# A state-space scan: the causal triangle moved from TensorE's sums to B times C, and two PSUM banks given new work

## The chip, the cores and the metric

The kernel runs on 8 cores of one Trainium2 chip. Each core runs the same program; all cores compute the first recurrence and the scan for all 8 batches, and each takes one batch (its own) from the second recurrence on. The metric is the device time of the slowest core in microseconds. Before the change it is 821.46 us, the median of 3 runs (821.01 to 821.93).

## The reference, cut to what matters

The program is a stack of blocks with residuals (gated recurrence, scan, recurrence, experts, attention, experts, quantised layers and more). The change is in the first attention-like block alone, a selective state-space scan over chunks of 128 tokens. The input holds 8 sequences of 512 tokens with 128 features. For each sequence the block projects the normalised input to z, x (256 features in 8 heads of 32), B and C (16 states each) and a step dt per head, runs a causal convolution of 4 taps and a Silu over x, B and C, and then the scan, which is, per head with rate a < 0:

```
h[t] = exp(dt[t] * a) * h[t-1] + dt[t] * B[t] x[t]      # state, 16 x 32
y[t] = C[t] . h[t] + D * x[t]
```

In chunks of 128 tokens this becomes, with cum the running sum of dt * a within a chunk:

```
y[t] = sum over s <= t of exp(cum[t] - cum[s]) * (C[t] . B[s]) * dt[s] x[s]      # own products
     + exp(cum[t]) * C[t] . H                                                    # from the chunks before
     + D * x[t]
H    = exp(total) * H + sum over s of exp(total - cum[s]) dt[s] B[s] x[s]
```

The restriction s <= t is the triangle of which this document speaks. A layer norm over y, a gate and an output projection follow.

## The kernel before, in words

`mamba_scan` works on 8 batches (the 8 sequences) of 4 chunks; one program text per engine, put in order by hand, with semaphores between engines. In iteration c of batch b each engine runs its share of chunk c's end and of chunk c + 1's beginning, and between them a part of the next batch's projections and convolution. A first pass (b = -1) computes the rates for all chunks and the first batch's projections; the last batch has no projections beside it.

TensorE, in order, in iteration c: `chunk_front` of chunk c + 1 turns x and B to tokens and forms B times C for all pairs of tokens, into one PSUM bank (lines 1885 to 1893). `chunk_differences` of chunk c + 1 forms cum[t] - cum[s] for 8 heads in banks 0 and 1: in each bank a product with `nsel` (L1901), a product of the identity with `mask` that adds -1e30 where s > t (L1902), and four products with `sel` (L1905). `chunk_turn` of chunk c - 1 turns y back to tokens (L1933). `chunk_back` of chunk c forms the part from the state (L1918), the state's sums (L1919) and the own products (L1926), sixteen weight loads of 32 columns. Then projections of the next batch (L1873): two after chunk 0 (`PROJECTED`), one after chunk 1, none after chunk 2, two after chunk 3; then the next batch's first front, and two more projections. In the last iteration of a batch the differences are those of the next batch's first chunk.

ScalarE copies the turned x and B to SBUF (`chunk_inputs`, L2018), takes the exponent of the differences into `Eb` (`chunk_decay`, L2025), starts the convolution's taps (L2003, L2008) and, at the end of a batch, runs four Silu's (L2046 to L2051) that the next batch's first front waits for, then two for z (L2057).

VectorE, in iteration c: `finish` of the chunk before (y = turned part + state's part, L2241, or L2243 in chunk 0), `advance` (state's part times exp(cum), L2219; new state, L2221 or L2223), `skip` (D times x, plus own products, into `yT`, L2231, two instructions), `mix` of chunk c + 1 (`Eb` times B times C, 128x1024, L2206), in chunk 3 `measure` (layer norm statistics of four chunks, L2249 and L2252), and the convolution's other taps (`other_tap`, L2191; `TAPPED`: three after chunk 0, two after chunk 1, one after chunk 2). After the batch comes the mix of the next batch's chunk 0, and two products with z (L2280).

GpSimd weighs the copied x twice per chunk (L2077, L2078), fades the state (L2084) and runs three taps per batch for which ScalarE scaled the inputs (L2090).

Waits and banks around the change: a front may write its bank when the mix of two chunks before has read it (`mixed`), as fronts use banks 2 and 3 by turns. Own products write columns 0 to 255 of bank 4, y's turn writes columns 256 to 511 of it, and own products wait for `y_used`, that is for the finish of the chunk before. The projections use banks 6 and 7 by turns and wait, through `p1_dve`, until VectorE's taps have read what the bank held: the projection after chunk 3 waits for the tap after chunk 2. ScalarE's third Silu waits for that tap as well.

Of the kernel before, what the change touches and what calls it, by code (L numbers as in the profile page):

```python
# [76 lines left out]
def fused_macaron_kernel(nc, x_in, w_in, e_in, s_in, q_in, own_in, out):  # L77


    with ExitStack() as ctx:  # L80
        def sb(name, shape, dt=F32):
            return ctx.enter_context(nc.sbuf_tensor(name, shape, dt))
# [9 lines left out]
        def w(name, rows=P):  # L92
# [12 lines left out]
        load_inputs(env, x_in, w_in, own_in)  # L105
        own = dict(env, NT=TPG, X=sb("own_X", [P, TPG, D]), XN=sb("own_XN", [P, TPG, D]),
                   XT=sb("own_XT", [P, TPG * P]), MV=sb("own_MV", [P, TPG, 2]))


        tgate_rnn(env, "r0", weights=True)  # L110
        mamba(env)
        own.update(attention_tiles(own, ctx), WE=sb("WE", [P, E_COLS]), experts_landed=ctx.enter_context(nc.semaphore("experts_landed")))
        tgate_rnn(env, "r1", own)
# [1608 lines left out]
def mamba_scan(env):  # L1722
# [4 lines left out]
    with ExitStack() as ctx:  # L1727
        sb, sem = phase(nc, ctx, "ms")
        sel = sb("sel", [P, MH * P], BF16)
        nsel = sb("nsel", [P, MH * P], BF16)  # L1730
        mask = sb("mask", [P, 4, P], BF16)
        yT = sb("yT", [P, DI])
# [28 lines left out]
        cs_cleared, cum_cleared, logged = sem("cs_cleared"), sem("cum_cleared"), sem("logged")  # L1761
        weights_ready, rest_copied = sem("weights"), sem("rest_copied")
        slanded = sem("slanded")
        prep = sem("prep")
# [48 lines left out]
        def _(pe):  # L1813
# [42 lines left out]
            def sums_copied():  # L1856
                pe.wait_ge(prep, 3)
                pe.wait_ge(cum_copied, 1)
                pe.wait_ge(cum_cleared, 1)
# [16 lines left out]
            def chunk_front(b, u, c):  # L1876

                ci = b * 4 + c
                p = c % 2
                cols = slice(c * P, (c + 1) * P)  # L1880
                if c == 0:
                    pe.wait_ge(conv_ready, b * 4 + 4)

                if ci == 0:

                    pe.wait_ge(rest_copied, 3)

                pe.wait_ge(mixed, ci + 1)
                T = banks[2 + p]
                for m in range(2):  # L1890
                    pe.transpose(T[:, m * P:(m + 1) * P], xc[:, u, m, cols], w("ident"))
                pe.transpose(T[:, DI:DI + 16], BT[:, u, cols], w("ident", 16)[:, 0:16])
                pe.matmul(T[:, DI + 16:DI + 16 + P], BT[:, u, cols], CT[:, u, cols], start=True, stop=True).then_inc(turned, 1)

            def chunk_differences(ci):


                pe.wait_ge(decay, ci + 1)
                cum = cumT[:, bass.ds(ci * P, P)]
                for q in range(2):  # L1900
                    pe.matmul(banks[q], cum, nsel[:, q * 512:(q + 1) * 512], start=True, stop=False)  # L1901
                    pe.matmul(banks[q], idb[:, :], mask[:, :, :].rearrange("p a b -> p (a b)"), start=False, stop=False)  # L1902
                    for h in range(4):
                        k = 4 * q + h
                        mm = pe.matmul(banks[q][:, h * P:(h + 1) * P], sel[:, k * P:(k + 1) * P], cum, start=False, stop=(h == 3))  # L1905
                mm.then_inc(diff, 1)

            def chunk_back(b, u, c):
# [12 lines left out]

                pe.wait_ge(y_used, ci + 2)
                pe.wait_ge(mixed, ci + 3)
# [5 lines left out]
            def chunk_turn(ci):  # L1929

                pe.wait_ge(skipped, (ci + 1) * 2)
                for m in range(2):
                    mm = pe.transpose(banks[4][:, DI + m * P:DI + (m + 1) * P], yT[:, m * P:(m + 1) * P], w("ident"))  # L1933
                mm.then_inc(y_sums, 1)
# [26 lines left out]
        def _(act):  # L1961
# [15 lines left out]
            def decays():  # L1977
# [5 lines left out]

                act.wait_ge(prep, 3)

# [25 lines left out]
            def chunk_inputs(ci):  # L2011
# [4 lines left out]
                if ci >= 2:  # L2016
                    act.wait_ge(intra, ci - 1)
                act.activation(xt[:, p, :], banks[2 + p][:, 0:DI + 16], ACT.Copy).then_inc(xt_ready, 1)  # L2018

# [100 lines left out]
        def _(dve):  # L2120
# [11 lines left out]
            def rates():  # L2132
# [4 lines left out]
                dve.tensor_copy(idb[:, :], w("ident"))  # L2137
                dve.tensor_copy(mask[:, :, :], w("negT").unsqueeze(1).to_broadcast([P, 4, P])).then_inc(prep, 1)
                dve.memset(cs, 0.0).then_inc(cs_cleared, 1)
# [42 lines left out]
            def other_tap(b, v, k, j):  # L2182
# [11 lines left out]
                if j == DCONV - 1:  # L2194
                    dve.wait_ge(taps, b * 6 + 3 * k + 3)
                    dve.sem_inc(p1_dve, 1)

            def mix(b, c):
                ci = b * 4 + c
                p = c % 2  # L2200
                dve.wait_ge(decay, ci + 2)
                bcs = banks[2 + p][:, DI + 16:DI + 16 + P].unsqueeze(1).to_broadcast([P, MH, P])


                dve.wait_ge(xt_ready, ci + 1)
                dve.tensor_tensor(Eb[:, p, :, :], Eb[:, p, :, :], bcs, ALU.mult).then_inc(mixed, 1)  # L2206

# [26 lines left out]
            def finish(ci):  # L2234

                b, c = divmod(ci, TPG)
                own = banks[4][:, DI:2 * DI]
                dve.wait_ge(y_sums, ci + 1)
# [15 lines left out]
            def one(b, u, scan, proj):  # L2254
                v = 1 - u
                for c in range(TPG):
# [8 lines left out]
                    if scan and c < TPG - 1:  # L2265
                        mix(b, c + 1)
                    if scan and c == TPG - 1:

                        measure(max(b * 4 - 1, 0), TPG if b else TPG - 1)
                    if proj and scan:  # L2270
# [15 lines left out]
            finish(G * TPG - 1)  # L2286
            measure(G * TPG - 1, 1)

# [242 lines left out]
```

## Time and profile before

| | |
|---|---|
| median of 3 runs | 821.46 us (821.01 to 821.93) |
| profiled execution, its own time | 818.15 us |
| its span on the slowest core (core 6) | 816.4 us; cores 812.6 to 816.4 us |
| TensorE busy | 639.2 us, 78% of the span, 3615 products |
| VectorE busy | 530.0 us, 65% |
| ScalarE busy | 355.3 us, 44% |
| GpSimd busy | 206.7 us, 25% |
| granted TensorE clock, mean of core 6 | 0.881 |

Times inside the span are counted from its first instruction. A timeline row has the start, the duration, the engine, the line of the kernel, the operation, its output and inputs by the program's names (`XN` stands for `Eb` too, which lies in it; `PS` is PSUM), the shape and how many instructions it holds; in brackets what the engine waited for just before. PE is TensorE, PEld its weight load, DVE VectorE, ACT ScalarE, POOL GpSimd. Products of TensorE are pipelined: the distance between two starts says more than the length of one.

### The profile page before, as it was taken

The numbers are of one execution on the slowest core, as the hardware profiler recorded it, in microseconds if no ns is written. First come the engines' busy times: TensorE is split into PE (matmuls) and PEld (weight loads), VectorE is DVE, ScalarE is ACT, GpSimd is POOL, SyncE is SP. The second block draws the span as 40 slices with busy tenths as digits, with TensorE's granted clock in tenths as the row PEclk, the third lists the DMA queues.
The fourth block names the chain that finished last, engine by engine and source line by source line (L and its number), as shares of the span: only waits on it lengthen the run. The fifth ranks groups of instructions, "written<-read, shape, count | busy, mean of one in ns | idle before, by whom it ended". The sixth has DMA issues, their size and how long they took to land. (4 is left out here: it accounts for less than half of the span.)

```text
span 816.4 us, 10811 instructions; the slowest of 8 cores (812.6 to 816.4 us)
## 1 busy us (share of the span) xinstructions
PE 639.2 (78%) x3615; PEld 382.6 (47%) x3649; DVE 530.0 (65%) x1447; ACT 355.3 (44%) x590; POOL 206.7 (25%) x289
## 2 busy tenths in 40 slices
PE   0899677999999996999799796898495524677975
PEld 0786354545544453677687362222253312443443
DVE  5466884778777777353497568882676767647623
ACT  1454346676666663332354332267231243132451
POOL 0300223434334442344662141000011302200000
PEclk9999777999999998899899796699697656578998
DMA  9100000000000000000300000200000000002000
GB/s 264 61 1 1 0 26 1 1 1 2 1 1 2 1 1 1 1 2 1 104 1 0 0 1 20 50 2 1 0 1 1 0 0 1 0 6 63 3 1 13
DMA packets 5727, 13.06 MB, mean 16 GB/s; under 512 B 1352, under 2 KB 4264, under 8 KB 5288
## 3 DMA queue, kind: packets, MB, share of 16 engines
q1 hardware_dynamic: 5240, 9.38, 4.0%
q10 hardware_dynamic: 432, 2.99, 1.1%
q8 instruction: 29, 0.48, 0.3%
q14 instruction: 26, 0.21, 0.1%
HBM read 9.25 MB, written 0.26 MB: 12 GB/s over the span
## 5 line engine op out<-in xcount | busy, mean ns | idle before, releaser
L1623 DVE TENSOR_REDUCE a_mx<-PS 128x1 f32<-128x512 f32 (+3 forms) x128 | 67.6, 583 | 21.0 <-PE PS L1453 12.6
L1563 ACT ACTIVATE a_Pb<-PS 128x1024 f32<-128x1024 f32 (+3 forms) x64 | 52.8, 866 | 58.4 <-PE PS L1488 29.6
L1873 PE MATMUL PS<-XT,W 128*128 128x512 f32 (+1 forms) x112 | 61.6, 662 | 0.0
L458 ACT ACTIVATE r_gates<-PS,W 128x256 f32<-128x256 f32 x96 | 41.0, 475 | 46.8 <-PE PS L415 44.7
L2206 DVE TENSOR_TENSOR XN<-XN,PS 128x1024 f32<-128x1024 f32 x32 | 38.7, 1211 | 20.6 <-ACT ms_xt L2018 18.0
L409 PE MATMUL PS<-XT,W 128*128 128x256 f32 x192 | 49.6, 396 | 1.6 <-DMA own_slot<-own 1.6
L415 PE MATMUL PS<-r_c,W 128*128 128x256 f32 x192 | 47.8, 386 | 0.0
L1451 PE MATMUL PS<-Ks,Qs 128*128 128x512 bf16 (+3 forms) x120 | 42.0, 394 | 6.5 <-DVE a_mx L1623 4.0
L2025 ACT ACTIVATE XN<-PS 128x1024 f32<-128x1024 f32 x32 | 33.0, 1030 | 24.8 <-PE PS L1905 24.7
L409 PEld LDWEIGHTS PS<-XT,W 128*128 128x128 f32 x192 | 37.9, 199 | 7.7 <-DMA own_slot<-own 2.0
L415 PEld LDWEIGHTS PS<-r_c,W 128*128 128x128 f32 x192 | 36.7, 196 | 4.8
L319 DVE SCALAR_TENSOR_TENSOR X<-PS,X 128x512 f32<-128x512 f32 x16 | 11.0, 690 | 42.2 <-PE PS L304 38.7
L1486 PE MATMUL PS<-Qs,Ks 128*128 128x512 bf16 (+3 forms) x123 | 33.9, 351 | 5.5 <-DMA Qs<-a_mT 3.6
L2077 POOL TENSOR_TENSOR ms_xw<-ms_xt,mb_ws 128x256 f32<-128x256 f32 x32 | 19.7, 615 | 66.3 <-ACT ms_xt L2018 66.3
L526 DVE TENSOR_TENSOR r_tmp<-r_gates,r_c 128x256 f32<-128x256 f32 x32 | 17.7, 552 | 29.0 <-ACT r_gates L458 28.5
L2191 DVE SCALAR_TENSOR_TENSOR ms_acc<-PS,W,ms_acc 48x511 f32<-48x511 f32 (+5 forms) x48 | 35.3, 736 | 1.0
L289 PE MATMUL PS<-W,own_XN 128*128 128x128 f32 x28 | 9.4, 468 | 32.0 <-DVE own_XN L261 27.3
L1451 PEld LDWEIGHTS PS<-Ks,Qs 128*128 128x128 bf16 x128 | 12.4, 102 | 41.2 <-DVE a_mx L1623 31.3
L396 PE MATMUL PS<-W,XN 128*128 128x128 f32 x64 | 11.2, 311 | 26.1 <-DVE XN L367 26.1
L2415 PE MATMUL PS<-mo_nT,W 128*128 128x512 f32 x64 | 31.0, 630 | 0.1
L2380 POOL TENSOR_TENSOR mo_gy<-mo_gt,mo_nT 128x512 f32<-128x512 f32 x16 | 20.4, 1273 | 39.0 <-ACT mo_gt L2362 39.0
L1502 PE MATMUL PS<-a_Pb,Va 128*32 128x512 f32 (+3 forms) x256 | 29.0, 525 | 0.4 <-ACT a_Pb L1563 0.4
(407 smaller groups left out, 1569.5 us busy)
## 6 DMA issues: line engine op xcount, KB each, us to landing
W<-w ACTq DMA_DIRECT2D x1, 1900.0 KB, 17.2
W<-w SPq DMA_DIRECT2D x1, 1900.0 KB, 21.1
WE<-e SPq DMA_DIRECT2D x1, 1536.0 KB, 7.5
X<-x SPq DMA_DIRECT2D x2, 512.0 KB, 9.0
X<-x ACTq DMA_DIRECT2D x2, 512.0 KB, 9.2
Qs<-a_qparts SPq DMA_DIRECT2D x12, 80.0 KB
Ks<-a_kparts SPq DMA_DIRECT2D x12, 80.0 KB
r_w_raw<-q SPq DMA_DIRECT2D x1, 560.0 KB, 7.9
```

Of the source, the lines that this page charges most:

```text
L409: pe.matmul(banks[3 * h_ + k][:, 0:HALF], w(wx), rows, start=True, stop=False)
L415: pe.matmul(banks[3 * h_ + k][:, 0:HALF], w(u), c[:, h_, :], start=False, stop=True).then_inc(sums_ready, 1)
L458: act.activation(gates[:, h_, k, :], banks[3 * h_ + k][:, 0:HALF], fn, bias=w(b)).then_inc(gate_ready, 1)
L1451: mm = pe.matmul(bank[:, 0:cols], Qs[:, h, qt * P:(qt + 1) * P], Ks[:, h, 0:cols], start=True, stop=not causal)
L1486: mm = pe.matmul(bank[:, q0:N], Ks[:, h, kt * P:(kt + 1) * P], Qs[:, h, q0:N], start=True, stop=not causal)
L1563: act.activation(Pb[:, kt % 2, 2 * pair:2 * pair + 2, q0:N], PS[:, 2 * pair:2 * pair + 2, q0:N], ACT.Exp).then_inc(exped, 1)
L1623: take(kind, n, lambda bank: dve.tensor_reduce(mx[:, g % 2, qt * JH + j:qt * JH + j + 1], bank[:, 0:cols], AX_X, ALU.max))
L1873: pe.matmul(banks[6 + (7 * v + k) % 2][0:rows, :], env["W"][:, a:a + rows], XT[:, bass.ds(b * N, N)], start=True, stop=True).then_inc(p1_f ...
L2025: act.activation(Eb[:, ci % 2, :, :].rearrange("p (q h) t -> p q (h t)", q=2), PS[:, 0:2, :], ACT.Exp).then_inc(decay, 1)
L2191: dve.scalar_tensor_tensor(acc[0:rows, i, j:N], bank[0:rows, 0:N - j], w("convw", rows)[:, i * DCONV + 3 - j:i * DCONV + 4 - j], acc[0:row ...
L2206: dve.tensor_tensor(Eb[:, p, :, :], Eb[:, p, :, :], bcs, ALU.mult).then_inc(mixed, 1)
L2415: mm = pe.matmul(banks[2 + m], env["W"][:, a:a + P], nT[:, u, k, :], start=(k == 0), stop=(k == 1))
```

## The change

The products with `mask` are gone, and with them the making of `mask`. The triangle of ones (`tri`) is now multiplied by VectorE with B times C, 128x128 from PSUM into a new SBUF tile `bct`, one instruction at the start of each mix. The mix itself becomes a scalar_tensor_tensor: it takes the smaller of `Eb` and 1 (where s > t the exponent is now of a positive number, which may be large) and multiplies by `bct`, repeated over the 8 heads; both inputs lie in SBUF. All fronts use bank 2, and wait for the triangle of the chunk before (`triangled`). y is turned into bank 3; the wait for `y_used` goes from own products to the turn, and own products wait for the skip of the chunk before, which reads bank 4. `measure` moves from iteration 3 to iteration 2, and covers chunks up to the second of its batch; after the last batch it covers two chunks instead of one. The tiles of the core's own batch are made after the scan instead of before it.

```diff
-        mask = sb("mask", [P, 4, P], BF16)
+        bct = sb("bct", [P, 2, P])
...
+        triangled = sem("triangled")
...
             def chunk_front(b, u, c):
...
-                pe.wait_ge(mixed, ci + 1)
-                T = banks[2 + p]
+                pe.wait_ge(triangled, ci)
+                T = banks[2]
...
                     pe.matmul(banks[q], cum, nsel[:, q * 512:(q + 1) * 512], start=True, stop=False)
-                    pe.matmul(banks[q], idb[:, :], mask[:, :, :].rearrange("p a b -> p (a b)"), start=False, stop=False)
...
             def chunk_back(b, u, c):
...
-                pe.wait_ge(y_used, ci + 2)
+                pe.wait_ge(skipped, ci * 2)
                 pe.wait_ge(mixed, ci + 3)
...
             def chunk_turn(ci):
                 pe.wait_ge(skipped, (ci + 1) * 2)
+                pe.wait_ge(y_used, ci + 2)
                 for m in range(2):
-                    mm = pe.transpose(banks[4][:, DI + m * P:DI + (m + 1) * P], yT[:, m * P:(m + 1) * P], w("ident"))
+                    mm = pe.transpose(banks[3][:, m * P:(m + 1) * P], yT[:, m * P:(m + 1) * P], w("ident"))
...
-                act.activation(xt[:, p, :], banks[2 + p][:, 0:DI + 16], ACT.Copy).then_inc(xt_ready, 1)
+                act.activation(xt[:, p, :], banks[2][:, 0:DI + 16], ACT.Copy).then_inc(xt_ready, 1)
...
-                dve.tensor_copy(mask[:, :, :], w("negT").unsqueeze(1).to_broadcast([P, 4, P])).then_inc(prep, 1)
...
+            def triangle(ci):
+
+                p = ci % 2
+                dve.wait_ge(xt_ready, ci + 1)
+                dve.tensor_tensor(bct[:, p, :], banks[2][:, DI + 16:DI + 16 + P], w("tri"), ALU.mult).then_inc(triangled, 1)
+
             def mix(b, c):
                 ci = b * 4 + c
                 p = c % 2
+                triangle(ci)
                 dve.wait_ge(decay, ci + 2)
-                bcs = banks[2 + p][:, DI + 16:DI + 16 + P].unsqueeze(1).to_broadcast([P, MH, P])
-
-
-                dve.wait_ge(xt_ready, ci + 1)
-                dve.tensor_tensor(Eb[:, p, :, :], Eb[:, p, :, :], bcs, ALU.mult).then_inc(mixed, 1)
+
+
+                dve.wait_ge(triangled, ci + 1)
+                dve.scalar_tensor_tensor(Eb[:, p, :, :], Eb[:, p, :, :], 1.0, bct[:, p, :].unsqueeze(1).to_broadcast([P, MH, P]),
+                                         ALU.min, ALU.mult).then_inc(mixed, 1)
...
             def finish(ci):
-                own = banks[4][:, DI:2 * DI]
+                own = banks[3][:, 0:DI]
...
                     if scan and c < TPG - 1:
                         mix(b, c + 1)
-                    if scan and c == TPG - 1:
-
-                        measure(max(b * 4 - 1, 0), TPG if b else TPG - 1)
+                    if scan and c == TPG - 2:
+
+                        measure(max(b * 4 - 2, 0), TPG if b else TPG - 2)
                     if proj and scan:
                         for k, j in TAPPED[c]:
                             other_tap(b + 1, v, k, j)
...
-            measure(G * TPG - 1, 1)
+            measure(G * TPG - 2, 2)
```

## Rows read from the trace of the kernel before

**Rows 1.** Windows view: the scan, and one microsecond of its first batch; columns: engines' busy us.

```profile
133.66:322.30 188.64, 174.45 (x1306) 91.84 (x1322) 142.91 (x306) 116.12 (x166) 75.94 (x109) 0.99 0.00 1
...
135.00:136.00 1.00, 1.00 (x2) 0.48 (x3) 0.63 (x1) 0.27 (x1) 0.59 (x2) 0.50 0.00 0
```

**Rows 2.** Waits view of one batch (205.92 to 229.59): us in total, times, longest.

```profile
PEld PS L1891 <- ACT ms_xc L2051: 2.6, 2, 1.3
...
PEld PS L1926 <- DVE mb_Y L2241: 1.5, 2, 1.0
```

**Rows 3.** Timeline of ScalarE, two batches: start us, us, engine, line, operation.

```profile
205.25 0.61 ACT L2051 ACTIVATE ms_xc<-ms_acc 128x512 f32<-128x512 f32 x1
...
228.92 0.61 ACT L2051 ACTIVATE ms_xc<-ms_acc 128x512 f32<-128x512 f32 x1
```

**Rows 4.** Timeline of TensorE in the same batch.

```profile
209.61 0.38 PE L1902 MATMUL PS<-ms_mask,mb_idb 128*128 128x512 bf16 x1 [0.16 <-issue]
...
209.82 0.39 PE L1905 MATMUL PS<-mb_cumT,ms_sel 128*128 128x128 bf16 x4
...
211.02 0.60 PE L1919 MATMUL PS<-ms_xw,ms_xt 128*16 128x256 f32 x2
...
212.18 2.12 PE L1873 MATMUL PS<-XT,W 128*48 128x512 f32 x4
...
217.19 0.39 PE L1919 MATMUL PS<-ms_xw,ms_xt 128*16 128x256 f32 x1
...
218.16 1.12 PE L1873 MATMUL PS<-XT,W 128*128 128x512 f32 x2
...
219.12 0.38 PE L1891 MATMUL PS<-W,ms_xc 128*128 128x128 f32 x2
...
227.14 1.99 PE L1873 MATMUL PS<-XT,W 128*128 128x512 f32 x4
```

**Rows 5.** Timeline of VectorE in the same batch.

```profile
214.44 2.29 DVE L2191 SCALAR_TENSOR_TENSOR ms_acc<-PS,W,ms_acc 48x511 f32<-48x511 f32 x3
...
219.02 1.20 DVE L2206 TENSOR_TENSOR XN<-XN,PS 128x1024 f32<-128x1024 f32 x1
...
224.01 1.20 DVE L2206 TENSOR_TENSOR XN<-XN,PS 128x1024 f32<-128x1024 f32 x1
...
225.14 0.73 DVE L2191 SCALAR_TENSOR_TENSOR ms_acc<-PS,W,ms_acc 128x509 f32<-128x509 f32 x1
...
226.09 0.42 DVE L2241 TENSOR_TENSOR mb_Y<-PS,ms_t 128x256 f32<-128x256 f32 x1 [0.21 <-DVE ms_acc L2191]
```

**Rows 6.** Timeline of GpSimd in the same batch.

```profile
224.30 0.61 POOL L2084 TENSOR_TENSOR ms_Hd<-ms_H,mb_etot 16x256 f32<-16x256 f32 x1
```

**Rows 7.** Timelines of GpSimd and of VectorE in the second recurrence.

```profile
416.24 1.27 POOL L491 TENSOR_TENSOR own_XT<-own_XT,r_masked 128x512 f32<-128x512 f32 x1
...
416.56 1.24 DVE L526 TENSOR_TENSOR r_tmp<-r_gates,r_c 128x256 f32<-128x256 f32 x1 [0.34 <-ACT r_gates L458]
```

**Rows 8.** Instructions of line L526: duration ns least, median, most.

```profile
L526 DVE TENSOR_TENSOR r_tmp<-r_gates,r_c x32: 414/426/1247, 29.8 to 446.8; 128x256 f32<-128x256 f32 x32
```

**Rows 9.** Groups of VectorE by line and form: busy us, mean ns.

```profile
L1028 DVE SCALAR_TENSOR_TENSOR r_w_t<-r_w_v,r_w_magic 128x1120 f32<-128x1120 f32 x1 | 1.3, 1319 | 0.0
...
L1636 DVE TENSOR_TENSOR a_at<-PS,a_rs 128x128 f32<-128x128 f32 x8 | 2.3, 292 | 0.3
```

**Rows 10.** Timelines of VectorE and TensorE ahead of the scan's loop.

```profile
103.47 3.81 DVE L2138 CAST ms_mask<-W 128x512 bf16<-128x512 f32 x1
...
113.58 0.42 DVE L2144 TENSOR_TENSOR mb_Y<-PS,W 128x256 f32<-128x256 f32 x1
...
110.30 2.74 PE L1819 MATMUL PS<-W,XT 128*128 128x8 f32 x24
```

**Rows 11.** Timeline of VectorE at the end of the scan.

```profile
319.13 1.38 DVE L2249 BATCH_NORM_STATS2 ms_st<-mb_Y 128x6 f32<-128x256 f32 x4
...
320.84 0.39 DVE L2241 TENSOR_TENSOR mb_Y<-PS,ms_t 128x256 f32<-128x256 f32 x1
```

More of the change, by code:

```diff
@@ L105, in fused_macaron_kernel @@
         load_inputs(env, x_in, w_in, own_in)
+        tgate_rnn(env, "r0", weights=True)
+        mamba(env)
         own = dict(env, NT=TPG, X=sb("own_X", [P, TPG, D]), XN=sb("own_XN", [P, TPG, D]),
                    XT=sb("own_XT", [P, TPG * P]), MV=sb("own_MV", [P, TPG, 2]))
-        tgate_rnn(env, "r0", weights=True)
-        mamba(env)
         own.update(attention_tiles(own, ctx), WE=sb("WE", [P, E_COLS]), experts_landed=ctx.enter_context(nc.semaphore("experts_landed")))
@@ L1856, in sums_copied @@
             def sums_copied():
-                pe.wait_ge(prep, 3)
+                pe.wait_ge(prep, 2)
                 pe.wait_ge(cum_copied, 1)
@@ L1878, in chunk_front @@
                 ci = b * 4 + c
-                p = c % 2
                 cols = slice(c * P, (c + 1) * P)
@@ L1982, in decays @@
                 act.activation(ry, rt, ACT.Exp).then_inc(act_done, 1)
-                act.wait_ge(prep, 3)
+                act.wait_ge(prep, 2)
             def copy_sums():
```

## The prediction

> **What bounds the kernel now.** I read the busy page by stages first (the windows view), then the waits of one steady batch, then that batch engine by engine in time. The scan is 188.6 us of the 816.4 us span, and in it TensorE is busy for 174.5 us, VectorE for 142.9 [rows 1]. Its batches repeat: the last Silu of a batch's front starts at 205.25 and at 228.92, a period of 23.67 us [rows 3]. Two things end waits on TensorE's critical order: its weight loads stand 2.6 us for that Silu (L2051) and 1.5 us, in two waits, for the final addition L2241 [rows 2]. So TensorE sets the pace, ScalarE's Silu chain closes the loop at the batch's end, and VectorE has some 5 us of room per batch. The question is whether that room is enough for what the change gives to VectorE.
>
> All sums below are in the times of the profiled execution (818.15 us, of which 816.4 are the span); it lies 3.31 us under the 821.46 us median, and I carry the difference in time to the median.
>
> **Part 1: the mask products.** A mask product takes 0.21 us from its start to that of the next product (209.61 to 209.82) [rows 4]. Two go per chunk: 0.43 us per chunk of TensorE, 13.7 us in 32 chunks. That is the most this part can give.
>
> **Part 2: own products without the wait for y.** In chunk 0 of a batch the state product starts at 211.02 and the next projection at 212.18, 1.16 us; in chunk 1, where own products aren't held, it is 217.19 to 218.16, 0.97 us [rows 4]. So the wait costs 0.19 us in chunk 0. The other one, in chunk 3, lies beside ScalarE's Silu chain, on which TensorE then waits anyway: worth nothing. Moving y's turn to bank 3 costs no instruction.
>
> By these, TensorE reaches the projection of chunk 1 (218.16) earlier by 0.43 + 0.19 + 0.43 = 1.05 us.
>
> **Part 3: the triangle.** VectorE gets one more 128x128 operation per chunk, out of PSUM. The nearest row is 0.29 us [rows 9]; with the wait for its own result (about 0.04) I take 0.33. TensorE's front of a chunk now waits for the triangle of the chunk before, since both use bank 2. That triangle stands behind the skip of two chunks before, which waits for own products. Where two projections lie between (chunk 0 to 1) there is time. Where one lies between there isn't: VectorE's mix starts 1.83 us after the state product (217.19 to 219.02) [rows 4, 5], so the triangle would be done 2.16 us after it, while the front could start 1.93 us after it (219.12) [rows 4].
>
> VectorE isn't as early as TensorE, moreover. Its mix of chunk 1 follows a decay that only one mask product pair precedes, 0.43 us. From the taps behind that mix: 214.44 - 0.43 + 2.29 = 216.30, then 0.2 to the next instruction and 0.42 for the finish (the pause and length seen at 226.09), so the next addition starts at 216.96 [rows 5], 0.18 us behind the 1.05 that TensorE won. The triangle stands at 219.02 - 0.87 = 218.15 and ends at 218.48; the front of chunk 3, at 219.12 before, starts at 218.5: 0.62 earlier instead of 1.05. With that chunk's own mask products gone it is again 1.05, and the mix of chunk 3 would start at 224.01 - 1.03 + 0.33 = 223.3.
>
> **Part 4: the mix from SBUF.** The old mix took 1.20 us for 1024 columns with one operand in PSUM [rows 5]. The new one has two float32 operands in SBUF. The nearest row is a scalar_tensor_tensor of two SBUF float32 operands, 1120 columns in 1319 ns [rows 9]: by columns 1.21, at most 1.32. I take 1.21, no change. The Trainium skill (Vector Engine (DVE) Microarchitecture Reference, "7. Points that are easy to get wrong") says that this instruction with two SBUF sources that are not bf16 runs at half throughput; the row speaks against it, and it is a rival below.
>
> Two SBUF operands have another price. In the second recurrence VectorE's L526, 0.43 us by its median [rows 8], took 1.24 when it was issued at 416.56 while GpSimd ran a tensor_tensor from 416.24 to 417.51: it got through only 0.14 us before GpSimd's end [rows 7]. In the batch, GpSimd works without a pause from the weighing of chunk 3 through the fade L2084 (224.30, 0.61 us) into the later taps [rows 6]. Moved by 1.06 with TensorE, the fade spans 223.24 to 223.85, and the mix of chunk 3 arrives at 223.3, inside it. Bounds: nothing (start 223.3), or until GpSimd's first pause, behind the next tap, at about 224.8. I take the fade's end less 0.14, 223.71, since in rows 7 the waiting VectorE was let in ahead of GpSimd's end.
>
> **Part 5: measure moved.** Four statistics and four aggregates hold VectorE for 1.71 us (319.13 to 320.84) [rows 11]. Before, they stood behind the skip of chunk 3, in VectorE's idle time before the next batch's mix. Now they stand in chunk 2 between the mix and the last tap L2191 (225.14) [rows 5]. The projection at 227.14 [rows 4] overwrites the bank that this tap reads, and waits for it; before it came 1.2 us behind it. After: 223.71 + 1.13 (mix to next start) + 1.71 + 0.73 = 227.3, and 0.2 more until the projections may start. They and their end take 1.8 to 2.0 us [rows 4], so the next front starts at 229.3 against 229.6. A batch gains 0.27 us, not 1.48: VectorE takes most of it back, and ScalarE's chain, earlier by over a microsecond, is no longer last. First batch: its measure covers two rows, so it gains about 1.3.
>
> **Before the loop.** The mask's cast, 3.81 us at 103.47, goes. The next row that matters, 113.58, then can't start before the raw rates, whose products end at 113.04 [rows 10]: at most 0.5 us, I take 0.45 (0 if the clearing of cs is held as that cast was). The first chunk's mask products save 0.43, as ScalarE waits for it. Together 0.9.
>
> **Last batch.** It has no projections to cover triangles: the fronts of chunks 2 and 3 wait, about 0.4 and 0.75 us more than the products save; and measure there holds VectorE before the last advance, with one statistic more at the end, 0.8 us. I take +1.7 (1.5 to 2.0).
>
> **Sum.** -0.9 - 1.3 - 6 x 0.27 + 1.7 = -2.1 us: 816.0 for the profiled execution, 819.4 for the median. Its own range is 817.5 to 821.
>
> **Rivals.**
> - *The mix gets in at once.* Start 223.3, 0.42 us earlier per batch: -0.9 - 1.3 - 6 x 0.67 + 1.5 = -4.7, 816.8. For it: GpSimd's spans are rough, and a few tenths' shift takes the mix out of the fade. Against: GpSimd has no gap there.
> - *The mix is shut out until GpSimd pauses* (slower). Place: mix of chunk 3; from about half a microsecond of shutting out, the batch is longer than before. Start 224.8 gives a front at 230.4, +0.8 per batch: -0.9 + 0.2 + 6 x 0.8 + 1.9 = +6, 827.5. Rows 7 show only a GpSimd instruction with a pause after it, so nothing excludes this.
> - *TensorE's clock falls.* TensorE now idles about 2 us, twice per batch or nearly, at the end of each batch. After the idle before the first batch the granted clock was 0.50 of full, 1.2 GHz (135 to 136) [rows 1]. If that came in every batch, two projections (1.99 us for their records) [rows 4] would take about as long again: +1.6 x 6 on top, 829.5. Against: the scan as a whole has 0.99, its idle times now being under 0.6 us.
> - *The mix at half rate*: 1.21 us more in each of three mixes on VectorE's path, some 3.3 us per batch and 25 over the scan, 846. By the skill's rule named above the time would be this. The 1319 ns row is twice as fast as that.
> - *The change does nothing*: own products then wait as long for something else, and the masks' time goes into triangle waits in all chunks: 821.5.
>
> **Chances.** Forecast 0.47, gets in at once 0.20, shut out 0.18, clock 0.06, nothing 0.06, half rate 0.03. About 0.2% (1.6 us) is what a measurement tells from no change. The forecast lies just beyond that bound: of its 0.47, 0.27 is faster and 0.19 the same. With the rivals: faster 0.47, same 0.25, slower 0.28. Range: 815.5, below the first rival, to 829, which takes in the shutting out and about half of the clock case.
>
> **What would show it.** The period between L2051's starts: 23.4 as forecast, 23.0 at once, 24.5 shut out. Triangle rows of 0.29 us, mix rows of 1.2 except for chunk 3's, 1.6. TensorE's front of chunk 3 waiting some 0.4 us for the triangle, and the projection of chunk 3 waiting for the tap L2191, behind bn_stats. GpSimd's later taps later by a microsecond. The prediction fails if ScalarE's Silu still releases the front, if mixes other than chunk 3's are long, or if the granted clock in the scan falls below 0.95.

## The result: 2.55% slower, and the profile after

The changed kernel takes 841.96 us (median of 4 runs, 840.1 to 844.62), the kernel before beside it 821.24 (4 runs, 820.39 to 821.93): a ratio of 1.0255, 95% interval 1.0223 to 1.0287. The forecast was 819.4, with a range up to 829. The profiled execution took 844.62 us, with a span of 842.8 on its slowest core, 6; below, all rows of after are of that core unless another is named.

The windows view first (columns as in [rows 1]): the scan, and then three stretches of one batch.

```profile
132.46:346.00 213.54, 183.68 (x1242) 95.07 (x1259) 158.38 (x333) 117.44 (x168) 89.45 (x109) 0.87 0.00 1
207.00:208.60 1.60, 0.19 (x5) 0.06 (x5) 1.60 (x2) 1.59 (x2) 1.46 (x2) 1.00 0.00 0
209.20:210.90 1.70, 0.02 (x3) 0.00 (x0) 1.56 (x7) 0.24 (x2) 0.17 (x1) 1.00 0.00 0
212.00:218.00 6.00, 6.00 (x12) 2.76 (x11) 3.02 (x6) 1.59 (x3) 2.17 (x2) 0.50 0.00 0
```

The scan of [rows 1] took 188.64 us at a mean granted clock of 0.99; this one takes 213.54 at 0.87. The 24.9 us more are nearly all of the 26.4 by which the spans differ. Within a batch TensorE twice has next to nothing to do (0.19 us of 1.60, then 0.02 of 1.70), and behind that it runs six microseconds at 0.50, which is 1.2 GHz.

The timeline of TensorE in that batch and in the next says what it waits for (start us, us, engine, line, operation, and in brackets the idle time and who ended it):

```profile
208.58 0.64 PE L1925 MATMUL PS<-XN,ms_xdt 128*32 128x128 f32 x16 [1.41 <-DVE XN L2211]
210.90 2.98 PE L1874 MATMUL PS<-XT,W 128*128 128x512 f32 x4 [1.68 <-DVEq L2195]
...
215.07 3.71 PE L1874 MATMUL PS<-XT,W 128*128 128x512 f32 x4
...
228.51 0.44 PE L1891 MATMUL PS<-W,ms_xc 128*128 128x128 f32 x2 [0.25 <-DVE ms_bct L2201]
...
236.16 0.65 PE L1925 MATMUL PS<-XN,ms_xdt 128*32 128x128 f32 x16 [1.41 <-DVE XN L2211]
238.48 3.25 PE L1874 MATMUL PS<-XT,W 128*128 128x512 f32 x4 [1.68 <-DVEq L2195]
```

Own products of chunk 3 (L1925) wait 1.41 us for the mix L2211, the projections (L1874) 1.68 for the semaphore that VectorE raises behind its last tap (L2195). In [rows 4] these projections came at 227.14 without a wait and took 1.99 us; now they take 2.98 and 3.25. The timelines of VectorE and GpSimd in the same batch show why the tap is late:

```profile
228.57 1.23 DVE L2211 SCALAR_TENSOR_TENSOR XN<-XN,ms_bct 128x1024 f32<-128x1024 f32 x1
...
233.03 0.27 DVE L2201 TENSOR_TENSOR ms_bct<-PS,W 128x128 f32<-128x128 f32 x1
233.41 2.60 DVE L2211 SCALAR_TENSOR_TENSOR XN<-XN,ms_bct 128x1024 f32<-128x1024 f32 x1
235.93 1.39 DVE L2255 BATCH_NORM_STATS2 ms_st<-mb_Y 128x6 f32<-128x256 f32 x4
237.36 0.38 DVE L2258 BATCH_NORM_AGGREGATE mb_YMV<-ms_st 128x2 f32<-128x6 f32 x4
237.65 0.71 DVE L2190 SCALAR_TENSOR_TENSOR ms_acc<-PS,W,ms_acc 128x509 f32<-128x509 f32 x1
...
232.70 0.62 POOL L2078 TENSOR_TENSOR ms_xdt<-ms_xt,mb_dt 128x256 f32<-128x256 f32 x1
233.28 0.60 POOL L2084 TENSOR_TENSOR ms_Hd<-ms_H,mb_etot 16x256 f32<-16x256 f32 x1
233.85 1.08 POOL L2090 TENSOR_TENSOR ms_acc<-ms_acc,XN 128x510 f32<-128x510 f32 x1
235.07 1.89 POOL L2090 TENSOR_TENSOR ms_acc<-ms_acc,ms_shifted 128x509 f32<-128x509 f32 x1
```

The mix of chunk 2 takes 1.23 us, that of chunk 3 2.60. It is issued at 233.41, inside GpSimd's fade (233.28), isn't let in at the fade's end, and works from about 236.01 - 1.23 = 234.78, shortly before the tap behind the fade ends (234.93); GpSimd's next tap then takes 1.89 instead of 1.08. After the mix come 1.7 us of statistics, and only then the tap. In [rows 5] mix and tap started at 224.01 and 225.14, 1.13 us apart; now it is 4.24.

For what follows, "a batch" is the time from the start of the mix of chunk 1 to that of the next batch's, and "the mixes" the time from the start of the first mix to that of the last of 32. Both are read on all 8 cores of a profiled execution. Before: 23.65 to 23.68 us per batch, the mixes 180.8 to 181.7. After: 25.7 to 28.9 per batch, the mixes 199.3 to 205.9. The first batch is left out of the figures per batch, as its front is another. On the chips of the experiments some cores of most runs, of the kernel before too, took 15 to 20 us longer outside the scan at a lower clock, so whole times there are read only where it is said, and the mixes carry the verdicts.

### The profile page after: what moved, and what is told of

Its sections match the earlier page's. It is cut to its first block and busy times, and to the rows that moved or that the text cites. A ratio compares the mean times of both kernels' runs of the same rounds, so it can differ in the third digit from the quotient of the medians.

```text
span 842.8 us, 10750 instructions; the slowest of 8 cores (832.2 to 842.8 us)
## 1 busy us (share of the span) xinstructions
PE 651.1 (77%) x3551; PEld 388.6 (46%) x3585; DVE 543.7 (65%) x1478; ACT 356.1 (42%) x590; POOL 219.9 (26%) x289
## 5 line engine op out<-in xcount | busy, mean ns | idle before, releaser
L1874 PE MATMUL PS<-XT,W 128*128 128x512 f32 (+1 forms) x112 | 77.8, 817 | 11.0 <-DVEq L2195 11.0
L1623 DVE TENSOR_REDUCE a_mx<-PS 128x1 f32<-128x512 f32 (+3 forms) x128 | 67.9, 583 | 22.3 <-PE PS L1453 13.9
L2211 DVE SCALAR_TENSOR_TENSOR XN<-XN,ms_bct 128x1024 f32<-128x1024 f32 x32 | 48.3, 1508 | 5.2 <-ACT XN L2025 2.4
L1451 PE MATMUL PS<-Ks,Qs 128*128 128x512 bf16 (+3 forms) x120 | 44.4, 414 | 6.0 <-DVE a_mx L1623 3.2
L1874 PEld LDWEIGHTS PS<-XT,W 128*128 128x128 f32 (+1 forms) x112 | 22.2, 229 | 38.1 <-issue 24.5
L1486 PE MATMUL PS<-Qs,Ks 128*128 128x512 bf16 (+3 forms) x123 | 35.7, 366 | 4.8 <-DMA Qs<-a_mT 3.5
L1925 PE MATMUL PS<-XN,ms_xdt 128*32 128x128 f32 x512 | 30.3, 285 | 8.3 <-DVE XN L2211 8.3
L526 DVE TENSOR_TENSOR r_tmp<-r_gates,r_c 128x256 f32<-128x256 f32 x32 | 17.6, 551 | 28.5 <-ACT r_gates L458 28.0
## 6 DMA issues: line engine op xcount, KB each, us to landing
W<-w SPq DMA_DIRECT2D x1, 1900.0 KB, 20.5
```

The lines of the kernel that those rows point to most:

```text
L1451: mm = pe.matmul(bank[:, 0:cols], Qs[:, h, qt * P:(qt + 1) * P], Ks[:, h, 0:cols], start=True, stop=not causal)
L1486: mm = pe.matmul(bank[:, q0:N], Ks[:, h, kt * P:(kt + 1) * P], Qs[:, h, q0:N], start=True, stop=not causal)
L1623: take(kind, n, lambda bank: dve.tensor_reduce(mx[:, g % 2, qt * JH + j:qt * JH + j + 1], bank[:, 0:cols], AX_X, ALU.max))
L1874: pe.matmul(banks[6 + (7 * v + k) % 2][0:rows, :], env["W"][:, a:a + rows], XT[:, bass.ds(b * N, N)], start=True, stop=True).then_inc(p1_f ...
L2211: dve.scalar_tensor_tensor(Eb[:, p, :, :], Eb[:, p, :, :], 1.0, bct[:, p, :].unsqueeze(1).to_broadcast([P, MH, P]), ALU.min, ALU.mult).the ...
```

## Experiments

Theory A: the last tap of a batch is put off by two things, by GpSimd (which shuts out a mix that reads SBUF twice) and by the moved statistics; TensorE stands idle for it and is then granted the lower clock, which costs at least as much as the waits.

**The statistics put back** (the changed kernel, `measure` in iteration 3 again).

```diff
-                    if scan and c == TPG - 2:
-                        measure(max(b * 4 - 2, 0), TPG if b else TPG - 2)
+                    if scan and c == TPG - 1:
+                        measure(max(b * 4 - 1, 0), TPG if b else TPG - 1)
...
-            measure(G * TPG - 2, 2)
+            measure(G * TPG - 1, 1)
```

> The changed kernel with one part undone: the statistics (measure) stand again in iteration 3, behind the skip, as in the kernel before. Theory A, the chain: chunk 3's mix is shut out by GpSimd (2.60 us instead of 1.23), measure (1.7 us) stands between it and the last tap, the next projection waits for that tap, TensorE idles some 3 us in all and then runs at half clock. With measure back the tap ends 1.7 us earlier, the projection starts right behind the own products, TensorE's longest idle time is 1.4 us, the granted clock stays at 1.00 and a batch takes about 22.8 us (before 23.67): 813 to 817 us. Mix rows of chunk 3 stay at 2.6 us. Theory B, the clock falls because the scan now gives TensorE less work (mask products gone) or because fronts wait for triangles: the clock falls here too, a batch takes over 25 us, 830 us or more.

Measured: 834.07 us median, 817.61 at best; the mixes 175.7 us on six cores, 180.2 and 181.4 on two. The mixes of chunk 3 still take up to 2.6 us, yet 35 of 48 batches last 22.6 us, a microsecond less than before; 13 last 24.2, although the clock was expected to hold. TensorE's rows of two batches of core 0:

```profile
197.45 0.64 PE L1925 MATMUL PS<-XN,ms_xdt 128*32 128x128 f32 x16 [1.37 <-DVE XN L2211]
198.07 1.98 PE L1874 MATMUL PS<-XT,W 128*128 128x512 f32 x4
...
220.03 0.65 PE L1925 MATMUL PS<-XN,ms_xdt 128*32 128x128 f32 x16 [1.37 <-DVE XN L2211]
220.65 3.46 PE L1874 MATMUL PS<-XT,W 128*128 128x512 f32 x4
...
196.00:200.00 4.00, 2.63 (x22) 1.33 (x22) 3.68 (x8) 3.87 (x6) 2.10 (x2) 1.00 0.00 0
221.00:225.00 4.00, 4.00 (x10) 1.55 (x8) 3.13 (x13) 2.21 (x4) 0.00 (x0) 0.57 0.02 4
```

The same idle time, the same products: 1.98 us at a granted clock of 1.00, 3.46 where it falls (0.57 over that stretch). The wait for the tap is gone in both. So the shut-out alone leaves most of the gain where the clock holds; what it costs is read below, against the kernel with both undone.

**TensorE kept busy** (the changed kernel with products of constants, which nothing reads, in its two idle times).

```diff
+                if c == TPG - 1 and b < G - 1:
+                    pe.wait_ge(triangled, ci + 1)
+                    filler(10)
                 pe.wait_ge(mixed, ci + 3)
...
+                    if scan and proj and c == TPG - 1:
+                        filler(14)
```

> The changed kernel with all its waits, plus idle products on TensorE (10 of 128x256 bf16 ahead of the own products of chunk 3, 14 ahead of the projections of chunk 3, into a bank that is free then), so that it isn't idle there. Theory A: the waits stay (mix of chunk 3 at 2.6 us, projection behind the tap), the clock stays at 1.00, and a batch takes about 24.4 us: 826 to 830 us, so that some 13 us of the loss of 21 are the clock's and the rest the waits'. Theory B (the clock has nothing to do with these idle times, or the longer batch is the waits' alone): 840 us or more.

Measured: 841.84 us median, 825.6 at best; the mixes 185.3 to 185.4 us on six cores (187.9 on two, whose first batch began at the lower clock). All 48 batches take 24.28 to 24.31 us, with mixes of chunk 3 of 2.6 us. Windows view and TensorE, core 0:

```profile
134.60:320.00 185.40, 176.64 (x1384) 99.61 (x1399) 153.70 (x319) 115.76 (x163) 89.36 (x109) 0.99 0.00 1
...
225.14 1.27 PE L1933 MATMUL PS<-ms_sel,mb_idb 128*128 128x256 bf16 x10
226.53 0.64 PE L1928 MATMUL PS<-XN,ms_xdt 128*32 128x128 f32 x16
227.11 1.70 PE L1933 MATMUL PS<-ms_sel,mb_idb 128*128 128x256 bf16 x14
228.95 1.98 PE L1874 MATMUL PS<-XT,W 128*128 128x512 f32 x4
```

Useless work makes the scan faster: with nothing else changed the clock stays at 2.4 GHz, and the mixes take 13.9 to 20.5 us less than in the changed kernel (185.4 against 199.3 to 205.9). What is left against before, 4.6 us, is not the price of the waits alone but that price less what the missing mask products give back; the seventh experiment tells the two apart.

**GpSimd made to wait** (the changed kernel, GpSimd's later taps held until the mix of chunk 3 has ended).

```diff
+                    if scan and proj and c == TPG - 2:
+                        pool.wait_ge(mixed, b * 4 + 6)
                     if proj:
                         for j in ((), (1,), (2, 3), ())[c]:
                             later_tap(b + 1, j)
```

> The changed kernel with one wait added on GpSimd: its two later taps of a batch start only when the mix of chunk 3 is done, so that behind the fade there is a pause. Theory A (VectorE is let in only where GpSimd pauses): the mix of chunk 3 takes 1.2 to 1.8 us instead of 2.6, the tap and the projection come 0.8 to 1.4 us earlier; 821 to 835 us, by whether the clock still falls with an idle time of 1.7 us ahead of the projection. Rival (the mix is slow there for another reason, as two SBUF operands and no GpSimd): mix rows stay at 2.6 us and the time at 840.

Measured: 846.55 us median (the kernel before beside it 839.01), over the 821 to 835 expected; the mixes 186.7 to 186.8 us on seven cores and 187.8 on one, against 199.3 to 205.9 in the changed kernel. Instructions of the mix's line (duration ns least, median, most; first and last start), GpSimd's fade and the mix of chunk 3, and TensorE in two batches of core 0:

```profile
L2213 DVE SCALAR_TENSOR_TENSOR XN<-XN,ms_bct x32: 1224/1227/1568, 134.4 to 321.1; 128x1024 f32<-128x1024 f32 x32
...
198.32 0.60 POOL L2084 TENSOR_TENSOR ms_Hd<-ms_H,mb_etot 16x256 f32<-16x256 f32 x1
...
198.45 1.56 DVE L2213 SCALAR_TENSOR_TENSOR XN<-XN,ms_bct 128x1024 f32<-128x1024 f32 x1
...
200.16 0.65 PE L1925 MATMUL PS<-XN,ms_xdt 128*32 128x128 f32 x16 [0.37 <-DVE XN L2213]
202.49 3.49 PE L1874 MATMUL PS<-XT,W 128*128 128x512 f32 x4 [1.68 <-DVEq L2197]
...
224.92 0.65 PE L1925 MATMUL PS<-XN,ms_xdt 128*32 128x128 f32 x16 [0.37 <-DVE XN L2213]
227.25 1.98 PE L1874 MATMUL PS<-XT,W 128*128 128x512 f32 x4 [1.69 <-DVEq L2197]
```

With the pause, no mix takes over 1.57 us. The mix is issued 0.13 us into the fade, as in the changed kernel, but is now let in at the fade's end: it works from 200.01 - 1.23 = 198.78, and the fade ends at 198.92. So most of the shut-out is gone, and with it a microsecond of idle time. The wait for the tap, 1.68, stays, as the statistics are still ahead of it. 17 of 48 batches take 23.25 us; in the others the clock falls (24.6 to 27.8).

**The triangle in PSUM** (the kernel before without mask products; the triangle is put on B times C in place, in alternating banks, and the mix reads it there, so it has one SBUF operand; banks of y and place of the statistics as before).

```diff
-                    pe.matmul(banks[q], idb[:, :], mask[:, :, :].rearrange("p a b -> p (a b)"), start=False, stop=False)
...
-                dve.tensor_tensor(Eb[:, p, :, :], Eb[:, p, :, :], bcs, ALU.mult).then_inc(mixed, 1)
+                dve.tensor_tensor(banks[2 + p][:, DI + 16:DI + 16 + P], banks[2 + p][:, DI + 16:DI + 16 + P], w("tri"), ALU.mult).then_inc(triangled, 1)
+                dve.wait_ge(decay, ci + 2)
+                dve.wait_ge(triangled, ci + 1)
+                dve.scalar_tensor_tensor(Eb[:, p, :, :], Eb[:, p, :, :], 1.0, banks[2 + p][:, DI + 16:DI + 16 + P].unsqueeze(1).to_broadcast([P, MH, P]),
+                                         ALU.min, ALU.mult).then_inc(mixed, 1)
```

> The kernel before with one part of the change done alone, and without its second SBUF operand: mask products gone, VectorE multiplies the triangle in place in PSUM, and the mix reads B times C from PSUM as before; fronts use banks 2 and 3 by turns, own products still wait for the final addition, measure stays. Theory A: no mix is shut out, TensorE does 0.43 us less per chunk, VectorE 0.33 us more, nothing stands ahead of the last tap: about 1 us per batch gained, 810 to 815 us. Theory B (less work on TensorE lets the clock fall, or VectorE's added work is what costs): 821 us or more.

Measured: 826.67 us median, 809.6 at best (the kernel before 839.01 and 835.52); the mixes 171.6 to 171.7 us on seven cores, 174.0 on one. Every mix takes 1.22 us (core 0), and a batch 22.5 to 22.6:

```profile
L2203 DVE SCALAR_TENSOR_TENSOR XN<-XN,PS x32: 1220/1221/1222, 132.7 to 304.4; 128x1024 f32<-128x1024 f32 x32
```

So the triangle in place of the mask products is worth 9 us where nothing shuts the mix out.

**The statistics moved alone** (the kernel before, with the first diff above the other way round).

> The kernel before, with only the statistics of Y moved from iteration 3 of a batch to iteration 2, ahead of VectorE's last tap; masks, mixing and banks stay. It asks whether that part alone makes the batches longer. Read from the time between the mixes of chunk 1 of one batch and the next: 23.66 us in the kernel before, 25.7 to 28.6 in the changed one, 24.30 in the changed one with filler products, 23.26 with GpSimd made to wait, 22.59 with the statistics put back. Theory A (statistics and shut-out add to each other: each puts the tap off, and only what passes the start of the projections costs): the tap comes some 1.8 us later, the projections find about 1 us of that still to wait for, 24.3 to 24.5 us per batch where the clock holds and about 1.5 us more where it falls, 826 to 836 us in all. Rival B (the shut-out alone does the harm): 23.7 us per batch, no wait for the tap, 819 to 822 us. Rival C (the statistics alone do it all): 25.5 us and more per batch with a falling clock in every one, 838 us or more.

Measured: 855.28 us median (the kernel before beside it 846.94); the mixes 192.1 to 194.7 us; 24 batches of 24.7 us, 24 of 26.3 to 28.0. VectorE and TensorE, core 0, and last TensorE's row in the kernel before (core 6):

```profile
227.38 1.20 DVE L2206 TENSOR_TENSOR XN<-XN,PS 128x1024 f32<-128x1024 f32 x1
228.51 1.39 DVE L2249 BATCH_NORM_STATS2 ms_st<-mb_Y 128x6 f32<-128x256 f32 x4
...
230.22 0.71 DVE L2191 SCALAR_TENSOR_TENSOR ms_acc<-PS,W,ms_acc 128x509 f32<-128x509 f32 x1
231.15 0.42 DVE L2241 TENSOR_TENSOR mb_Y<-PS,ms_t 128x256 f32<-128x256 f32 x1 [0.21 <-DVE ms_acc L2191]
...
207.52 1.98 PE L1873 MATMUL PS<-XT,W 128*128 128x512 f32 x4
...
231.63 0.64 PE L1926 MATMUL PS<-XN,ms_xdt 128*32 128x128 f32 x16 [2.24 <-DVE mb_Y L2241]
232.21 3.38 PE L1873 MATMUL PS<-XT,W 128*128 128x512 f32 x4
...
226.57 0.64 PE L1926 MATMUL PS<-XN,ms_xdt 128*32 128x128 f32 x16 [0.54 <-DVE mb_Y L2241]
```

The size is near Theory A's 24.3 to 24.5, the place is not: TensorE waits at own products for the final addition behind the tap (2.24 us; 0.54 before), not at the projections. A move of statistics within the order, of no work added, costs a microsecond per batch, and 1.6 to 3.3 more where the clock falls.

**The triangle through SBUF alone** (the kernel before, with the triangle in a tile in SBUF and the mix of the change; banks and statistics as before).

> The kernel before, with only the mask products taken out and the triangle put on B times C through a tile in SBUF from which the mix reads; banks and statistics stay. It asks what the shut-out costs where nothing else puts the tap off. Theory A: the mix of chunk 3 takes 2.6 us as in the changed kernel, the tap follows it and is done just before the projections need it, 22.5 to 22.7 us per batch where the clock holds and 24.2 where it falls (as with the statistics put back), first mix to last 172 to 180 us, 811 to 820 us in all. Rival B (the shut-out alone does the harm): mix of 2.6 us and 24.3 us or more per batch, 826 us or more. Rival C (the statistics alone): 22.5 us per batch, the clock never falls, 811 us.

Measured: 831.88 us median, 813.58 at best (the kernel before 846.94 and 833.68); the mixes 173.5 to 175.2 us on seven cores, 179.2 on one; 38 batches of 22.5 to 22.6 us, 10 of 24.2 to 24.3. The mix of chunk 3 takes 1.46 in most batches, not the 2.6 that Theory A expected. GpSimd and VectorE, core 1:

```profile
216.47 0.61 POOL L2078 TENSOR_TENSOR ms_xdt<-ms_xt,mb_dt 128x256 f32<-128x256 f32 x1
217.05 1.59 POOL L2084 TENSOR_TENSOR ms_Hd<-ms_H,mb_etot 16x256 f32<-16x256 f32 x1
...
216.33 0.27 DVE L2201 TENSOR_TENSOR ms_bct<-PS,W 128x128 f32<-128x128 f32 x1
216.71 1.46 DVE L2204 SCALAR_TENSOR_TENSOR XN<-XN,ms_bct 128x1024 f32<-128x1024 f32 x1
```

Here the mix is issued half a microsecond earlier against GpSimd: inside the weighing, not inside the fade. It is let in at the weighing's end, and it is the fade that waits (1.59 instead of 0.60). So whether the mix is shut out for 0.2 us or for 1.4 hangs on a few tenths of a microsecond.

**Both undone** (the changed kernel with the statistics back and GpSimd waiting: the first and third diffs together).

> The changed kernel with both suspects undone: the statistics back in iteration 3, and GpSimd's later taps of iteration 2 held until the mix of chunk 3 has ended. What is left of the change is the triangle, the banks and the early release of the inputs. Theory A: mix of chunk 3 at most 1.6 us, no wait of the projections for a tap, 22.5 us per batch in all of them and the clock at full speed, first mix to last 171.5 to 173 us, 810 to 814 us in all. Rival D (something else in the change costs too: the turned inputs in one bank, so that the fronts wait for the triangle, or y in bank 3): 23 us or more per batch, and waits of the fronts for the triangle in the trace.

Measured: 828.16 us median (the kernel before beside it 846.94), over the 810 to 814 expected; the mixes, as expected, 171.7 to 171.8 us on four cores, 174.3 to 174.4 on the four whose first batch began at the lower clock; 40 batches of 22.2 us and 8 of 22.56, none with a fall; mixes of at most 1.58 us. The fronts of chunk 3 do wait for the triangle, 0.25 us as in the changed kernel, and the batch is still under the 22.5 expected. Against this kernel the two waits cost 185.4 - 171.8 = 13.6 us over the mixes where the clock holds; the 4.6 above are these less the 9.0 (180.8 - 171.8) that the rest of the change gives.

**The triangle in PSUM, more rounds.**

> The same kernel as in the fourth experiment (the kernel before, without mask products, the triangle put on B times C in place in its bank of PSUM, the mix reading it there; banks and statistics as before), timed in more rounds. Theory A: mixes of 1.22 us, 22.5 us per batch, a clock that never falls in the scan, first mix to last 171.7 us against 180.8 before, 9 us saved: a ratio of 0.988 to 0.990 to the kernel before. The rival, that part of the saving comes back later in the kernel: 0.993 or more.

Measured: 826.56 us median, 811.47 at best (the kernel before 846.94 and 833.68); the mixes 171.7 us on six cores, 174.1 on two. The ratio is left to the last pair of runs.

**Statistics back, and TensorE kept busy in the one idle time left** (ten filler products ahead of own products of chunk 3, as above).

> The changed kernel with the statistics put back in iteration 3 and, as the only addition, ten products of constants into an unused part of bank 2 ahead of the own products of chunk 3, where TensorE sat idle 1.37 us in the first experiment (GpSimd's shut-out and the mix of 2.6 us stay). Nothing reads them. In the first experiment batches were 22.59 us or 24.2 us long, differing from core to core. Theory A (the 1.6 us are TensorE's clock alone, and its idle time brings the fall about): 22.6 us in every batch of every core, the clock at full speed from the second batch on, the mix of chunk 3 still 2.6 us, first mix to last 172 to 175 us. Rival (the longer batches come from another wait, and the low clock only goes with it): batches of 24 us stay, filler or not.

Measured: one run, 839.54 us; all 48 batches take 22.58 to 22.65 us. TensorE, core 5:

```profile
220.13 1.26 PE L1933 MATMUL PS<-ms_sel,mb_idb 128*128 128x256 bf16 x10
221.48 0.64 PE L1928 MATMUL PS<-XN,ms_xdt 128*32 128x128 f32 x16
222.19 1.98 PE L1874 MATMUL PS<-XT,W 128*128 128x512 f32 x4
```

The 24.2 us batches of the first experiment are gone from every core, while the mix of chunk 3 is as long as it was there (2.56 to 2.62, in one batch 2.2). So the 1.6 us were the clock's. The mixes take 174.0 to 176.5 us, since on seven cores the clock still falls once, at the very end or in the first batch.

**The two best, timed together.**

> The same kernel as in the seventh experiment, timed in more rounds beside the next one: 22.2 us per batch, first mix to last 171.8 us (174.4 where the first batch begins at the low clock), a ratio of 0.986 to 0.990 to the kernel before.

> The same kernel as in the fourth and eighth experiments, beside the one of the seventh: 22.5 us per batch, first mix to last 171.7 us, a ratio of 0.986 to 0.990 to the kernel before. By Theory A what is left of the change beside the triangle (the banks, the early release of the inputs) is worth 0.3 us per batch at most, so the two agree to 2 us.

Measured: both undone 0.985 of the kernel before (95% interval 0.9806 to 0.9895), the triangle in PSUM 0.9842 (0.979 to 0.9895); the mixes of both undone 171.8 us on five cores and 174.2 to 174.3 on three, whose first batch began at the lower clock, those of the triangle in PSUM 171.6 to 171.8 on all eight. The intervals are wide and overlap almost wholly: either beats the kernel before, by about 1.5%; neither beats the other. The changed kernel was not timed beside them; by its 1.0255 to the kernel before both beat it too.

Put together, at full clock, per batch: both undone 22.20, shut-out alone 22.59 (+0.39), statistics alone 23.25 (+1.05), both 24.29 (+2.09, of which the filler itself may be 0.1). Alone they would add to 1.44; together they cost 0.65 more, which fits a room ahead of the tap that is spent only once. TensorE's wait at own products and projections at the end of a batch and the share of batches with a fall go together, if not strictly: 0.37 us none (both undone), 0.54 none (before), 0.92 none (triangle in PSUM, where one batch in six has 1.20, without a fall too), 1.15 in 10 of 48 (triangle through SBUF), 1.37 in 13 (statistics back), 2.24 in 24 (statistics alone), 0.37 and 1.68 in 31 (GpSimd waits), 1.41 and 1.68 in all 48 (the change).

## Why the prediction was wrong

*Parts 1 and 2* held. Mask products and the wait for y should have given 1.48 us per batch if nothing took it back; both undone gives 23.66 - 22.20 = 1.46. The 0.19 us for y come out by themselves: in chunk 0 the state product starts 1.16 us ahead of the projection with the triangle in PSUM, where own products still wait for y (205.54 to 206.70, core 5), and 0.97 with both undone (201.93 to 202.90).

*Part 3* held within tenths: triangles of 0.27 to 0.29 us, a wait of the front of chunk 3 of 0.25 instead of 0.4. Its sum 216.30 + 0.2 + 0.42 is 216.92 and not 216.96, which changes nothing below.

*Part 4* is where it broke. The instruction's own length was right: 1.23 us against 1.21. By the Trainium skill (Vector Engine (DVE) Microarchitecture Reference, "7. Points that are easy to get wrong") it would have run at half throughput; 1.23 us against the old mix's 1.20 says no. The collision with the fade was foreseen too, and its two bounds stated, 223.3 and 224.8. The step that failed is the choice between them: being let in at the fade's end was taken from one row where GpSimd had a pause after its instruction [rows 7], although GpSimd has none here [rows 6]. The run shows the upper bound: let in when the tap behind the fade ends. The row stood for another situation, and the prediction even said so in the rival. The third experiment bears this out: with a pause behind the fade, a mix issued at the same point of it takes 1.56 us and works from 0.14 us before the fade's end, which is the value the forecast took. The Trainium skill (SBUF — State Buffer, "SBUF: two separate sides") has the instruction that starts first, GpSimd's or a VectorE one with two SBUF inputs, hold the shared ports until its end; the trace agrees for one instruction (1.59 us for a fade that met a mix in the sixth experiment), and shows GpSimd keeping them over the seam to its next instruction as well (2.60 us).

*Part 5* held in kind: the projections wait for the tap behind the statistics. With the mix 1.1 us later than taken, that wait became 1.68 us. As the rival "shut out" had it, +0.8 per batch; with the clock held it is 24.29 - 23.66 = +0.63.

*The clock* is the second step that failed, and by size the larger one. It was given a chance of 0.06, because in the scan before idle times were short. But that rival's own premise, two idle times of about 2 us, was what the prediction's Part 5 built, and what the shut-out made longer; a condition that one's own steps bring about is no rival of small chance beside them. It was mis-sized too: 1.6 us per batch was taken from two projections (and its sum, 819.4 + 6 x 1.6, is 829.0 and not 829.5), whereas the batches of the changed kernel are 1.4 to 4.6 us longer than the 24.29 at full clock, as the fall also takes in the front and up to four projections more (six microseconds at 0.50 in the window above). On core 6, the slowest, which sets the time, the mixes take 25.1 us more than before (205.9 against 180.8). From the first mix to the second it is 8.75 us instead of 6.47, at a granted clock of 0.54 instead of 0.83: +2.3. The first batch gains 1.6 (24.11 to 22.51, 1.3 expected). The six batches behind it cost 23.2, where 1.6 less was forecast: 6 x 0.63 = 3.8 of it would be there at full clock, and 19.4 are the clock's. The last two mixes add 1.3.

Of the three signs by which it would fail, one came: the granted clock of the scan is 0.87. Mixes other than chunk 3's take 1.41 us at most, and the front of the next batch (L1891, 213.68) starts right behind the projections of 210.90, without a wait for the Silu.

*Before the loop* 0.9 us was expected. On core 6 VectorE was free earlier, but the raw rates for which it then waits came later: 24 products took 5.13 us where [rows 10] have 2.74.

```profile
109.61 5.13 PE L1820 MATMUL PS<-W,XT 128*128 128x8 f32 x24
114.78 0.42 DVE L2143 TENSOR_TENSOR mb_Y<-PS,W 128x256 f32<-128x256 f32 x1 [5.45 <-PE PS L1820]
```

The granted clock was at its lower level there, and core 5 of the kernel before shows the same 5.13 us, so this need not be the change's doing. Over the eight cores the first mix starts at 133.2 to 136.8 us after and at 134.7 to 138.3 before; cores differ by more than the 0.9, so what the part gave stays open.

*Last batch*: +1.7 was expected (1.5 to 2.0). From the mix of its chunk 1 to the end of the last statistics it takes 16.1 to 16.4 us instead of 13.9, +2.2 to 2.4, and 15.1 with both undone. The fronts of chunks 2 and 3 wait 0.95 and 1.11 us for the triangle, where 0.4 and 0.75 over the products' saving were taken:

```profile
331.59 0.44 PE L1891 MATMUL PS<-W,ms_xc 128*128 128x128 f32 x2 [0.95 <-DVE ms_bct L2201]
...
336.43 0.44 PE L1891 MATMUL PS<-W,ms_xc 128*128 128x128 f32 x2 [1.11 <-DVE ms_bct L2201]
```

## What to carry over

Before work is moved ahead of an instruction in a fixed order, ask who waits for that instruction at the far end, and add up everything that the same change puts ahead of it: a delay that nearly fits into the room alone (0.39 us per batch here) costs more beside a second one (0.65 above the sum of the two). When the working of a prediction itself makes TensorE's idle times two to three times as long as in the kernel before (0.54 us became 1.41 and 1.68 here), the lower clock belongs into the sum and not among the rivals of small chance; products that nobody reads are a cheap way to find out how much of a loss is the clock. A broadcast operand that can stay in PSUM keeps VectorE clear of GpSimd: the same triangle, left in PSUM and with the statistics where they were, gave a gain of about 1.5% instead of a loss of 2.55%.

## What was not expected of the hardware

A VectorE instruction with two SBUF operands that meets a busy GpSimd was let in at one seam between GpSimd's instructions (weighing to fade, 1.46 us) and not at another (fade to tap, 2.4 to 2.6 us in six of the eight batches). What tells the two seams apart was not tried; a pause behind the fade opened the second one (1.57 us at most). After the same idle time the clock fell in one batch and held in the next (3.46 and 1.98 us for the same four projections, after 1.37 us both times), and cores of one execution differ in which; what decides it stays open, so that a kernel with such idle times differs in its spans from core to core (832.2 to 842.8 us after, 812.6 to 816.4 before).
